# Graph layers in 128-row tiles with fp16 high and low parts, a four-tile ring for the sums, and x kept on chip

## The diff under test

All hardware loops of the layers become straight code that follows a plan computed when the kernel is built (which tile's work stands at which chunk). Node tiles have 128 rows. The table rows become 256 fp16 high parts and 256 low parts (1024 bytes as before); edge matmuls take the two parts against an fp16 one-hot, weight matmuls take three fp16 products. `agg` shrinks to a ring of four tiles plus a margin. x, the normalised rows and the hidden rows stay on chip, so that the self rows and the residual are not loaded again. One-hots are made four at a time, the gather ring has 16 buffers, both layers' weights have a place of their own. A gather reads its indices straight from `idx` and has one wait. The path for edges that don't fit the plan is left out here.

```diff
-TN = 125
-GR = 8
+GR = 16
+OB = 4
+NOB = 3
+RT = 4
+LIN_PIECES = 9
+LIN_N = 2 + 3 * KT + 3 * NB
+READY = [max(c for c in range(NCH) if low(c) < P * (t + 1)) for t in range(NT)]
+for _t in range(NT):
+    LINAT.append(max(READY[_t] + 4, LINAT[-1] + LIN_PIECES + 1 if LINAT else 0))
...
-    lnx = nc.dram_tensor("lnx", [N, D], F32, kind="Internal").ap()
+    lnx = nc.dram_tensor("lnx", [N, 2 * D], F16, kind="Internal").ap()
-        agg = sb("agg", [P, KT, R, NCOL])
+        agg = sb("agg", [P, KT, R, RCOL])
+        xs = sb("xs", [P, NT, D])
...
         @block.gpsimd
...
+            order_check(eng)
+            for t in range(LB[-1][0]):
+                eng.wait_ge(ln_hi, t + 1)
+                eng.tensor_tensor(ln_rows[:, t, D:2 * D], lnf[:, t, :], ln_rows[:, t, 0:D],
+                                  ALU.subtract).then_inc(ln_lo, 1)
...
-                    def gather(g, j):
-                        s = j % GR
-                        eng.wait_ge(idx_ready, L * NHALF + 2 * g + j // GR + 1)
-                        eng.wait_ge(chunk_mm, MM_CREDIT + L * NCH + GC * g + j - GR + 1)
-                        eng.sem_inc(passed, 1)
-                        eng.indirect_dma_start(out=gath[s], out_offset=None, in_=table[L][:, :],
-                                               in_offset=bass.IndirectOffsetOnAxis(
-                                                   ap=idx_slot[:, j:j + 1], axis=0)).then_inc(gathered[s], 16)
...
-                    with eng.Fori(0, NG) as g:
-                        for j in range(GC):
-                            gather(g, j)
-                    for j in range(CREST):
-                        gather(NG, j)
+                    table_stored(L)
+                    for c in range(NCH):
+                        g = L * NCH + c
+                        if g >= GR:
+                            eng.wait_ge(chunk_mm, g - GR + 1)
+                        eng.indirect_dma_start(out=gath[g % GR], out_offset=None, in_=table[L][:, :],
+                                               in_offset=bass.IndirectOffsetOnAxis(
+                                                   ap=idx[:, c:c + 1], axis=0)).then_inc(gathered[g % GR], 16)
...
         @block.tensor
...
+                    for c in range(STEPS):
+                        if c < NCH:
...
+                            for h in range(KT):
+                                for part in range(2):
+                                    ins = eng.matmul(pchunk[g % SR][:, h * SC:(h + 1) * SC],
+                                                     gath[s][:, part * D + h * P:part * D + (h + 1) * P], hot,
+                                                     start=(part == 0), stop=(part == 1))
+                            ins.then_inc(chunk_mm, 1)
+                        if c in SELFAT:
+                            t = at(SELFAT, c)
+                            turn_self(L, t, fast_self_use(L, t))
+                        for t in range(NT):
+                            j = c - LINAT[t]
+                            if 0 <= j < LIN_PIECES:
+                                products(L, t, LIN_N * j // LIN_PIECES, LIN_N * (j + 1) // LIN_PIECES)
...
         @block.vector
...
+                def one_hots(L, q):
...
+                    eng.tensor_tensor(onehot[:, b % NOB, 0:n, :],
+                                      pattern[:, :].rearrange("p (a s) -> p a s", a=1).to_broadcast([P, n, SC]),
+                                      keyT[:, OB * q:OB * q + n].rearrange("p (a s) -> p a s", s=1).to_broadcast([P, n, SC]),
+                                      ALU.is_equal).then_inc(onehot_ready, 1)
```

More of the change, by code:

```diff
@@ L77, with rows_of, low, high @@
 WSCALE = 64.0
-FG = 4 * TN
-HR = 4
[L80 to L91, removed]
+NB = KT * R
+NW = KT * (R + 1)
+WIN = 12
+SC = R * WIN
+RT = 4
+RN = RT * P
+RCOL = RN + WIN - 1
+GR = 16
+SR = 4
+OB = 4
+NOB = 3
+GC = 16
+SLOPE = 7.53125
+DEV = 32.0
+RSQRT_MAGIC = float(0x5F3759DF)
+NEWTON = [1.0, -0.5, 0.0625, -0.5 * 0.0625 ** 3]
+RSQRT_N = 10
+RSQRT_STEPS = 12
+TAIL_N = 4 + RSQRT_N
+LIN_PIECES = 9
+LIN_N = 2 + 3 * KT + 3 * NB
+XG = [(0, 4), (4, 8), (8, 12), (12, 16), (16, 20)]
+LB = [(0, 8), (8, 16), (16, 20)]
+CONV = 3
+WC = NW // CONV
+GSEM = 6
+FG = 4 * P
+HR = 4
+FGROUPS = NT // 4
+def rows_of(t):
+    return P if t < NFULL else MLAST
+def low(c):
+    return SLOPE * c - DEV
+def high(c):
+    return SLOPE * c + DEV
+READY = [max(c for c in range(NCH) if low(c) < P * (t + 1)) for t in range(NT)]
+FIRST = [min(c for c in range(NCH) if high(c) + WIN - 1 >= P * t) for t in range(NT)]
+LINAT = []
+for _t in range(NT):
+    LINAT.append(max(READY[_t] + 4, LINAT[-1] + LIN_PIECES + 1 if LINAT else 0))
+SPLITAT = [s - 2 for s in LINAT]
+SELFAT = [s - 3 for s in LINAT]
+ENDAT = [s + LIN_PIECES for s in LINAT]
+XFAT = [s + 23 for s in LINAT]
+STEPS = XFAT[-1] + 1
+def at(table, c):
+    return table.index(c) if c in table else None
+def fast_self_use(L, t):
+    return t if L == 0 else NT + max(2 * t - 1, 0)
+def fast_xf_use(t):
+    return NT + min(2 * t + 2, 2 * NT - 1)
+def general_self_use(L, t):
+    return t if L == 0 else NT + 2 * t
+def general_xf_use(t):
+    return NT + 2 * t + 1
 def program(nc, x, src, dst, etype, gW, gS, gB, Wr, br, W1, b1, W2, b2, gamma, beta, out):
-    lnx = nc.dram_tensor("lnx", [N, D], F32, kind="Internal").ap()
-    h1 = nc.dram_tensor("h1", [N, D], F32, kind="Internal").ap()
+    lnx = nc.dram_tensor("lnx", [N, 2 * D], F16, kind="Internal").ap()
+    h1 = nc.dram_tensor("h1", [N, 2 * D], F16, kind="Internal").ap()
     table = [lnx, h1]
@@ L132, in program @@
         bet = sb("bet", [P, D])[:, :]
-        small = sb("small", [P, 128])
-        colsum = sb("colsum", [P, KT, NT])
+        gam = sb("gam", [P, D])[:, :]
+        colsum = sb("colsum", [P, KT, 2, NT])
+        gath = [ring[:, i * 2 * D:(i + 1) * 2 * D] for i in range(GR)]
+        lnf = h_rows[:, :, :].rearrange("p t d -> p (t d)").bitcast(F32).rearrange("p (t d) -> p t d", d=D)
+        xfr = ln_rows[:, :, :].rearrange("p t d -> p (t d)").bitcast(F32).rearrange("p (t d) -> p t d", d=D)
+        Wraw = turned[:, 0:NW * D].rearrange("p (k d) -> p k d", d=D)
@@ L251, in program @@
         WrT = small[:, 108:108 + KT * NE].rearrange("p (k e) -> p k e", k=KT)
[L256 to L284, removed]
+        zero = small[:, 126:127]
+        ln_cols = hf[:, :, :].rearrange("p b d -> p (b d)")
         ln_stats = ln_cols[:, 0:6 * NT].rearrange("p (t s) -> p t s", s=6)
@@ new lines, in _, with table_stored @@
+            eng.wait_ge(edges_ready, 1)
+            bad = eng.value_load(order_bad, min_val=0, max_val=1)
+            def table_stored(L):
+                if L == 0:
+                    eng.wait_ge(lnx_out, 16 * (len(LB) + 1))
+                else:
+                    eng.wait_ge(h_out, 16 * NT)
+            with eng.If(bad == 0):
+                for L in range(2):
+                    table_stored(L)
[6 more added lines that the diff above has]
+                                                   ap=idx[:, c:c + 1], axis=0)).then_inc(gathered[g % GR], 16)
@@ new lines, in _, with fetch @@
+            with eng.Else():
+                eng.iota(gpat_i[:, :], pattern=[[R * P // 2, 2], [1, R], [R, P // 2]], base=0,
+                         channel_multiplier=0).then_inc(gen_pat, 1)
+                def fetch(T, c):
+                    eng.tensor_copy(idx_now, idx[:, bass.ds(c, 1)]).then_inc(gen_idx, 1)
+                    eng.wait_ge(gen_idx, T * NCH + c + 1)
+                    eng.sem_inc(passed_g, 1)
+                    eng.indirect_dma_start(out=gath[0], out_offset=None, in_=table[T // NT][:, :],
+                                           in_offset=bass.IndirectOffsetOnAxis(
+                                               ap=idx_now, axis=0)).then_inc(gen_in[T // GSEM], 16)
+                for T in range(2 * NT):
+                    if T % NT == 0:
+                        table_stored(T // NT)
+                    if T > 0:
+                        eng.wait_ge(gen_mm, T * NCH)
+                    fetch(T, 0)
+                    with eng.Fori(1, NCH) as c:
+                        eng.wait_ge(gen_mm, T * NCH + c)
+                        eng.sem_inc(passed_g, 1)
+                        fetch(T, c)
@@ new lines, in _ @@
+            eng.wait_ge(ends_in, 32)
+            for t in range(NT):
+                m = rows_of(t)
+                eng.wait_ge(tail, TAIL_N * (t + 1))
+                eng.tensor_tensor(xs[0:m, t, :], xs[0:m, t, :], bet[0:m, :], ALU.add).then_inc(beta_added, 1)
+            for q in range(FGROUPS):
+                n = FG if q < FGROUPS - 1 else N - FG * q
+                for k in range(2 * FT):
+                    eng.wait_ge(high_ready, 2 * FT * q + k + 1)
+                    eng.tensor_tensor(hid[:, q % 2, k, 1, 0:n], g32[k % HR][:, 0:n], hid[:, q % 2, k, 0, 0:n],
+                                      ALU.subtract).then_inc(low_ready, 1)
@@ new lines, in turn_xf @@
+            def turn_xf(t, selfs):
```

(162 more changed lines are left out.)

1016 lines of the change are left out of this document (460 added, 556 removed).

## The computation

```python
def _rgcn_layer(x, W, self_w, b, src, dst, edge_type, num_nodes):
    xW = jnp.einsum('ni,rio->rno', x, W)
    msg = xW[edge_type, src]
    agg = jax.ops.segment_sum(msg, dst, num_segments=num_nodes)
    return agg + x @ self_w + b
...
h = relu(_rgcn_layer(layernorm(x), W1, self_w1, b1, src, dst, edge_type, 2500))
x = x + _rgcn_layer(h, W2, self_w2, b2, src, dst, edge_type, 2500)
# feed-forward: mean over the nodes -> softmax routing -> the same top 2 of 8 experts for all nodes
u = layernorm(x)
x = x + layer_norm(u + sum_e w_e * (gelu(u @ W1[e] + b1[e]) @ W2[e] + b2[e])) # times gamma, plus beta
```

## Baseline

| what | value |
| --- | --- |
| median of 3 runs (lowest to highest) | 1074.11 us (1071.85 to 1077.34) |
| span of the profiled execution | 1075.4 us |
| busy in the span: PE / PEld / DVE / ACT / POOL | 883.7 / 709.1 / 567.5 / 267.7 / 700.7 us |
| mean granted TensorE clock | 0.924 |
| chain that ended last, by engine | PE 56%, DMA 22%, issue 9%, DVE 8%, POOL 2% |
| edge matmuls (L769, fp32, 128x96), 2664 of them | 445.8 us busy, 296 ns each |
| weight matmuls (L746, fp32, 128x256), 1280 of them | 379.7 us busy, 398 ns each |

### Its profile

How to read it: one execution, slowest core, us unless ns; L and a number is a source line. 1 busy time by engine, 2 the same in 40 slices (tenths; PEclk the granted TensorE clock), 3 DMA queues, 4 the chain that set the end, 5 groups by cost and what they waited for, 6 DMA issues and landing times.

```text
span 1075.4 us, 20758 instructions
## 1 busy us (share of the span) xinstructions
PE 883.7 (82%) x5041; PEld 709.1 (66%) x5041; DVE 567.5 (53%) x2004; ACT 267.7 (25%) x491; POOL 700.7 (65%) x754
## 2 busy tenths in 40 slices
PE   0049998999998998995898889989888999559994
PEld 0047766777766776874787768777667777326774
DVE  1624444444444444431556566566566665559875
ACT  2301222212212212130123223223223211155530
POOL 0267777777777777754777777777777777335530
PEclk9995999998999999996589999999999999769997
DMA  3263434334434334435344343343443443020011
GB/s 114 77 193 108 117 115 122 116 115 123 115 114 124 114 115 123 115 95 163 106 115 120 114 123 116 115 123 116 114 125 113 117 123 108 11 89 1 20 38 38
DMA packets 58778, 113.49 MB, mean 106 GB/s; under 512 B 11759, under 2 KB 37434, under 8 KB 58746
## 3 DMA queue, kind: packets, MB, share of 16 engines
q0 software_dynamic: 31968, 87.34, 28.2%
q1 hardware_dynamic: 25018, 24.00, 7.1%
q10 hardware_dynamic: 1760, 1.79, 0.5%
HBM read 105.40 MB, written 7.68 MB: 105 GB/s over the span
## 4 chain that ended last, share of the span: by engine, by line
PE 56%; DMA 22%; issue 9%; DVE 8%; POOL 2%; DVEq 2%; SPq 1%; ACT 0%; POOLq 0%; ACTq 0%
PE pchunk L769 25%; PE plin L746 18%; DMA ring<-h,idx_slot 9%; DMA ring<-lnx,idx_slot 8%; PE pchunk L848 4%; DVE agg L1043 3%; PE plin L741 3%; DMA bulk<-in_x 2%; POOL ring L498 2%; DMA lnx<-bulk 1%; PE plin L737 1%; PE pmisc L865 1%; PE ptr L865 1%; PE pxf L865 1%; PE plin L865 1%
## 5 line engine op out<-in xcount | busy, mean ns | idle before, releaser
L769 PEld LDWEIGHTS pchunk<-ring 128*128 128x128 f32 x2664 | 408.7, 208 | 220.3 <-issue 118.8
L769 PE MATMUL pchunk<-ring 128*128 128x96 f32 x2664 | 445.8, 296 | 109.3 <-DMA ring<-lnx,idx_slot 38.4
L1043 DVE TENSOR_TENSOR agg<-agg,pchunk 128x192 f32 x666 | 235.7, 354 | 368.6 <-PE pchunk L769 365.3
L498 POOL DMA_INDIRECT ring<-lnx,idx_slot x333 | 315.3, 947 | 121.3 <-issue 72.3
L498 POOL DMA_INDIRECT ring<-h,idx_slot x333 | 315.2, 946 | 119.0 <-issue 70.8
L746 PE MATMUL plin<-bulk,stage 128*125 128x256 f32 x1280 | 379.7, 398 | 0.0
L1025 DVE TENSOR_SCALAR ring<-pattern,keyT 128x96 f32<-128x96 f32 x666 | 194.9, 293 | 57.4 <-issue 57.4
L746 PEld LDWEIGHTS plin<-bulk,stage 128*125 128x125 f32 x1280 | 209.3, 195 | 9.5
L606 ACT ACTIVATE idx_slot<-idx 128x8 int32 (+1 forms) x84 | 17.2, 207 | 440.9 <-PE pchunk L769 436.7
L542 POOL TENSOR_TENSOR agg<-ring,agg 128x500 f16<-128x500 f32 x40 | 49.2, 1240 | 52.5 <-ACT agg L692 50.0
L580 ACT ACTIVATE stage<-agg 128x1000 f32 (+1 forms) x80 | 78.3, 1030 | 0.0
(11 more groups left out here) (141 smaller groups left out, 473.6 us busy)
## 6 DMA issues: line engine op xcount, KB each, us to landing
ring<-lnx,idx_slot POOLq DMA_INDIRECT x333
ring<-h,idx_slot POOLq DMA_INDIRECT x333
bulk<-in_L_gnn_W SPq DMA_DIRECT2D x2, 2048.0 KB
bulk<-lnx SPq DMA_DIRECT2D x20, 125.0 KB
h<-bulk SPq DMA_DIRECT2D x20, 125.0 KB
bulk<-h SPq DMA_DIRECT2D x20, 125.0 KB
bulk<-in_x SPq DMA_DIRECT2D x20, 125.0 KB
out_rows<-agg SPq DMA_DIRECT2D x20, 125.0 KB
```

Source lines behind the costliest of these rows:

```text
L498: eng.indirect_dma_start(out=gath[s], out_offset=None, in_=table[L][:, :], in_offset=bass.IndirectOffsetOnAxis(ap=idx_slot[:, j:j + 1], ax ...
L769: ins = eng.matmul(pchunk[j % SR][:, h * SC:(h + 1) * SC], gath[s][:, h * P:(h + 1) * P], onehot[j % SR], start=True, stop=True)
L1043: eng.tensor_tensor(to, to, pchunk[j % SR][:, 0:KT * SC].rearrange("p (h r n) -> p h r n", h=KT, r=R), ALU.add).then_inc(chunk_add, 1)
```

## Expected

The prediction took GpSimd's gathers to bound both graph layers. From 1074 us it took 146 us for a faster gather pace and added 11 us, about 939 us, stated as 945 us; the range was 910 to 1083 us.

## Measured

New time over old: 1.0319, so slower.

The changed kernel takes 1106.88 us, median of 4 runs (1105.19 to 1109.41), beside 1073.94 us (1071.85 to 1077.34) before: a ratio of 1.0319, 95% interval 1.0289 to 1.0349. It is slower by 3%, where 945 us was forecast. The profiled execution spans 1103.4 us. Ratios and their intervals stand here as recorded; the medians beside them divide to within 0.003 of them.

What follows compares the result with a forecast made beforehand.

Steps and rivals of the forecast that it cites:

- GpSimd bounds the layers: Both graph layers: GpSimd's 333 gathers each set the time, one starting every 1.25 us; faster TensorE work alone buys little.
- The gap of 0.30 us belongs to the semaphore increment, and the pace falls to 1.03 us: Between gathers: the increment makes most of the gap; without it about 0.08 us is left, pace 1.03 instead of 1.25 us.
- The 146 us of the forecast: Both layers' gathers: 666 at the new pace cost 686 us instead of 832 us, 146 us less.
- The analogy that led there: GpSimd's beta additions, with an increment, idle about 0.25 us each; its small chained operations without one 0.05 to 0.1 us.
- The gather's own time stays 0.946 us: Each gather in both layers: 0.946 us of work, with only the gap after it taken to shrink.
- the fp16 TensorE work fits under the pace: Both layers: TensorE's fp16 work should fit under the gathers' new pace of 1.03 us.
- The rival named: Both layers: the gap belongs to the gather, pace stays 1.25 us, only the additions remain, 1083 us; no separate chance given.
- the prediction's own additions: Before the first gather and at both layer ends: 3 us plus 4 us at each end, 11 us together.
- The chance of 0.20 for a slower kernel: Whole kernel: chance 0.20 that the change makes it slower, beside faster 0.69 and same 0.11.
- 3 us more before the first gather: Start of the kernel: 3 us added for splitting the normalised rows.
- 4 us at each layer end: Two layer ends: 4 us added at each, as the products of the last two tiles now both follow the last chunk.
- The feed-forward part stays: Feed-forward part of the kernel: its time was taken as unchanged.

## Afterwards

### Why the prediction was wrong

**The main cause.** Both kernels are paced by GpSimd's 666 gathers, and in the changed kernel VectorE holds them back. The change gave VectorE operations that read two tensors from SBUF (fp32 sums less their fp16 high part, weights less theirs, one-hots by comparing two broadcast tensors), and a gather that begins while one runs waits for its end: 138 of the 666 were held, 43 us in sum, where before it was ten with 0.6 us. The gathers' busy time rose from 630.5 to 677.3 us, by 46.8 us, and the time by 33 us, from 1073.94 to 1106.88 us; in the profiled spans, 28 us apart, the other stretches gave back 19 us. With the splits moved to ScalarE (their true low parts left out) and the one-hots made by one-input operations, in the otherwise unchanged kernel, the gathers were busy 635.4 us, and it took 1061.39 us, 0.9908 of the kernel before beside it. With only the splits moved it took 1078.71 us beside the same runs of before: the two-input one-hots alone cost 17 us, and taking the splits off VectorE is what brings the ratio to the kernel before from 1.0319 to 1.0071. The median gather stays at 953 ns instead of 946 ns in these runs too, 5 us over all 666; where that comes from was not tried.

Two inputs are not the condition. With the splits and the one-hots both made by operations of one SBUF input, still on VectorE, the gathers were 656.5 us busy and the kernel took 1084.32 us: the one-input split of 1024 columns (0.71 us) holds gathers too. The one-input one-hots hold them as well, but at 0.26 to 0.29 us each by no more than 0.08 us; with these alone edited the kernel took 1096.15 us. Not every operation from SBUF to SBUF does it: the statistics operation (one SBUF input, 0.43 us for 256 columns) held none of the six gathers that began under it in all these runs and the kernel before. So what counts is the kind of operation and how long it still runs when a gather begins; what divides the one-input kinds was not tried.

The Trainium skill, page SBUF — State Buffer, section "Who interferes with whom", says that a VectorE instruction with two SBUF inputs contends with a GpSimd instruction that reads SBUF, and one in a 2-port mode with GpSimd in general; these traces agree with both kinds, the two-input one above and the one-input split that ran at double rate on VectorE (0.71 us instead of 1.22 us for 1024 columns). The same page, section "A bandwidth-pool intuition that's wrong (but worth ruling out)", has the blocked side end about 115 ns behind VectorE; here a gather ended 0.12 us behind a one-input split that had begun 0.26 to 0.49 us into it, while one that was held from its start, by either kind, ended 0.81 to 0.84 us behind the operation. The page lets whichever begins first hold the other for its whole length; here a two-input operation that began 0.19 us into a gather neither waited (0.55 us, its usual time) nor delayed it (0.95 us).

**GpSimd bounds the layers: right.** The gathers stood 0.30 us apart in the changed kernel too, whatever the profile named as releaser (664 of the 666 gaps; the other two are the starts of the layers), and the faster TensorE work (busy 276 us instead of 373 us in layer one's gathers) bought nothing there.

**The gap of 0.30 us belongs to the semaphore increment, and the pace falls to 1.03 us: wrong.** This was the failed step. The increment and one of the two waits are gone, and every gather in the trace but the first of each layer still has 0.30 us of idle time before it. Even with VectorE's holds gone, gathers began every 1.26 us (418.0 us for 332 steps). It belongs to the gather or to the handing over between two, not to what was written between them; what it consists of was not tried. The 146 us of the forecast were this term. The analogy that led there was loose: the beta additions with 0.25 us of idle time stand in a loop with register work before each, the gathers at a layer's end do not, and the prediction had itself set that work aside as no cause.

**The gather's own time stays 0.946 us: wrong, and not argued at all.** The prediction took "the fp16 TensorE work fits under the pace" as the whole question of the other engines, and did not ask whether VectorE's new work could reach the gathers. VectorE is in fact little busier (608 us instead of 568 us); what counts is what it runs when a gather begins.

**The rival named, that the gap stays and the time is 1083 us: right about the gap, short in its time.** By the prediction's own additions it would be 1074 + 11, or 1085 us. It had no term for longer gathers, which cost 47 us; and with the gathers freed the same kernel took 1061 us, so the additions were mis-sized as well: +11 us forecast, -18.9 us in the profiled spans (-17.0, +8.2 and -10.1 us), point by point below. The chance of 0.20 for a slower kernel had no path of its own, and the range ended at 1083 us.

**3 us more before the first gather: wrong sign.** It begins 17.0 us earlier. The chain of waits of the changed kernel there (start us, duration us):

```profile
2.26 8.68 DMA xs<-in_x
...
37.18 0.27 SPq L385
37.49 4.32 DMA lnx<-ln_rows
41.81 0.76 issue
42.58 1.53 POOL ring L492
```

And two links of the kernel before:

```profile
1.33 25.80 DMA bulk<-in_x
...
43.06 15.29 DMA lnx<-bulk
```

The piece of x that this chain waits for is in at 10.9 us, where the kernel before waited for its own until 27.1 us, and the last store of the table lands after 4.3 us instead of 15.3 us. VectorE's statistics stand between them. Which part of the new loading (five pieces instead of three, in another order with the edge lists) does it was not tried.

**4 us at each layer end: half of what came between the layers, and the wrong sign at the end. The feed-forward part stays: wrong by 7 us.** Between the layers 8.2 us were lost. The chain there:

```profile
489.57 4.65 PE plin L757 x35
...
495.36 1.37 DVE stage L1003 x2
...
496.78 1.80 issue
...
501.04 7.15 PE plin L757 x48
...
509.52 2.28 DMA h<-h_rows
...
512.07 0.95 POOL ring L492
```

Here 35 products of the last tile but one and all 48 main products of the last tile (4.65 and 7.15 us) stand behind the last chunk, where the kernel before had four and 32 (0.90 and 6.92 us); and between the two tiles the split (1.37 us) and then 1.80 us of waiting for ScalarE, which clears a tile of the ring ahead of the rows' output, are in the chain. After layer two the same surplus of products stands, but the end came 10.1 us sooner. Of these, 3.1 us lie between the last gather and the first expert product of the feed-forward part (39.5 us instead of 42.6 us), 2.0 us in its products (106.4 us instead of 108.4 us) and 5.0 us behind the last of them (10.2 us instead of 15.1 us); what shortened the last two was not tried. In the first stretch the kernel before had a stall of its own, which the prediction missed. Its timeline (GpSimd and VectorE):

```profile
910.18 11.73 POOL L532 TENSOR_TENSOR agg<-agg,bet 125x256 f32 x18
...
914.22 8.04 DVE L1017 TENSOR_TENSOR agg<-xft,agg 128x125 f16<-128x125 f32 x2
```

Two subtractions with two SBUF inputs took 8.04 us beside 18 beta additions of GpSimd, and the products of the last tile waited for what followed them; the same pair took 0.48 us at 937.06 us, with GpSimd idle. The changed kernel's chain holds no such stall there.

### What to carry to other kernels

Where GpSimd's gathers set the pace, look at every VectorE operation beside them that goes from SBUF to SBUF, and at how long it is: with two SBUF inputs, or as a scaling or comparison of one, it held gathers here, and four short operations cost less than one long one. An operation with one of its two inputs in PSUM, or ScalarE's, held none. A gap that is the same after every instruction of a kind belongs to that instruction until a row shows it without it; do not credit it to a neighbour by analogy. Before adding up gains of other engines, ask whether the pacing instruction itself can become longer.

### What the runs showed of the hardware

- A gather that begins while VectorE reads two SBUF tensors, 0.04 us or more after that operation's start, takes 0.95 us plus what that operation has left, less 0.13 us; 138 of 666 gathers were held, up to 2.5 us long. Operations with one PSUM and one SBUF input (the 666 additions of 354 ns) held none. An operation with two SBUF inputs that began 0.19 us into a gather did not hold it.
- One-input operations from SBUF to SBUF with an fp16 result hold a gather that begins under them by the same measure: the one-hots of 0.26 to 0.29 us in 21 gathers by 0.03 to 0.08 us, the splits of 0.69 us by more. A split that began 0.26 to 0.49 us into the gather held it too, until 0.12 us behind its own end (47 gathers of the kernel with splits and one-hots of one input).
- The hold goes both ways: two VectorE subtractions with two SBUF inputs took 8.04 us beside GpSimd's back-to-back additions and 0.48 us with GpSimd idle; seven one-input splits that began 0.54 to 0.74 us into a gather took 0.73 to 0.93 us instead of 0.69 us.
- From one gather's end to the next one's start there are 0.30 us, with one wait or two, with or without a semaphore increment between, in a loop or in straight code.
- TensorE's granted clock, of 2.4 GHz, was 0.774 in the mean instead of 0.924 (0.76 and 0.72 in the two layers, where it was 0.93 and 0.92), with TensorE less busy (276 of 442.5 us in layer one's gathers, where it was 373 of 415.5 us); a layer paced by gathers hardly got longer by it (418 us at 0.78 with the splits on ScalarE and one-input one-hots, beside 415.5 us at 0.93 before).
